# Attention with 16 heads: row-tiled scores, column-tiled mix and sums, one straight program

## The edit

The loop over groups becomes one straight program over all 64 units of a sublayer, with one barrier at its end. The preparation of a group (8 steps) is spread over the units of the group before, and goes, like the output projections, through one PSUM bank; only the first group's preparation stands ahead of the units. A unit now holds the four heads that lie in one block of 32 rows of the two blocks of queries. Keys are written twice instead of eight times (even and odd heads zeroed), and scores are products of 32 contracted rows on row tiles, the tiles of two units alternating, each writing a bank of its own. Values are padded to 32 columns, so that the mix is four products on four column tiles, which give the output already transposed; the sums over the probabilities come from four more such products with ones, and VectorE no longer reduces each unit. VectorE inverts the sums and scales once for a sequence, and the transposes of the output are gone. The transposed probabilities of a unit go through one bank instead of two. The columns of the weights are reordered on the host to match.

```diff
+    parity, ones_half, ident = C["parity16"], C.split("ones_half", 2), C["ident"]
+    RING, UNITS, PREP = 4, 4 * B, 8
+    LAST = UNITS + 9
     with ExitStack() as stack:
...
+xnT, qT, kT = sb("xnT", [P, KC, GT]), sb("qT", [P, 2, KC, GT]), sb("kT_by_parity", [P, 2, KC, 2, GT])
+v = sb("v_padded", [P, 2, GB, 2, 8, 32])
+sm, pT, mx = sb("probs", [P, RING, BANK]), sb("probsT", [P, 2, BANK]), sb("max", [P, RING, 4])
+rsum, oT = sb("sums_inverse_t", [P, D]), sb("oT", [P, 2, D])
...
+T, stage, O, sums = core.bank[4], core.bank[5], core.bank[6], core.bank[7]
...
+def stage_uses(t):
+    uses = []
+    if t % 16 in (0, 2, 3, 4, 6, 7, 8, 10) and t < UNITS - 16:
+        uses.append(("prepare", t // 16 + 1, (0, 2, 3, 4, 6, 7, 8, 10).index(t % 16)))
+    if t % 4 == 1 and t >= 9:
+        uses.append(("out", (t - 9) // 4, None))
+    return uses
...
+        def prepare(g, i):
+            n, e = stage_count("prepare", g, i), g % 2
+            source = ctxT[:, e] if cross else xnT
+            if n:
+                pe.wait_ge(s.staged_taken, n)
...
+        def scores(pair):
+            g, j = pair // 8, pair // 2 % 4
+            rows, e = (2 * (pair % 2), 2 * (pair % 2) + 1), g % 2
+            if pair % 8 == 0:
+                pe.wait_ge(s.staged_taken, prepared(g))
+            if pair >= 2:
+                pe.wait_ge(s.masked, 2 * pair - 2)
+            for c in range(KC):
+                for r in rows:
+                    p = slice(32 * r, 32 * r + 32)
+                    last = pe.matmul(core.bank[r][:, c * D:(c + 1) * D].rearrange("p (e k) -> p e k", e=2),
+                                     qT[p, e, c, j * P:(j + 1) * P], kT[p, e, c, :, j * P:(j + 1) * P], start=True,
+                                     stop=True, tile_position=(32 * r, 0))
+                    if c == KC - 1:
+                        last.then_inc(s.scores_ready, 1)
+        def turn(u):
+            pe.wait_ge(s.exped, u + 1)
+            if u:
+                pe.wait_ge(s.probsT_ready, u)
             for i in range(4):
+                last = pe.transpose(T[:, i * P:(i + 1) * P], sm[:, u % RING, i * P:(i + 1) * P], ident)
+            last.then_inc(s.probs_turned, 1)
+        def mix(u):
+            g, j, r = u // 16, u // 4 % 4, u % 4
+            b, half = r // 2, r % 2
+            pe.wait_ge(s.probsT_ready, u + 1)
+            if r == 0 and u:
+                pe.wait_ge(s.oT_ready, u // 4)
+            for to, by in ((O, None), (sums, ones_half[:, half, :])):
                 for c in range(KC):
+                    for e in range(2):
+                        q = 2 * c + e
+                        w = v[:, g % 2, j, half, 4 * c + 2 * b + e, :] if by is None else by
+                        last = pe.matmul(to[32 * q:32 * q + 32, b * P:(b + 1) * P], w,
+                                         pT[:, u % 2, q * P:(q + 1) * P], start=(half == 0), stop=(half == 1),
+                                         tile_position=(0, 32 * q))
+            last.then_inc(s.mixed, 1)
+        def project(n):
+            pe.wait_ge(s.staged_taken, stage_count("out", n))
+            pe.wait_ge(s.oT_ready, n + 1)
+            for b in range(2):
+                last = pe.matmul(stage[:, 0:D], oT[:, n % 2, b * P:(b + 1) * P], wout[:, b, :], start=(b == 0),
+                                 stop=(b == 1))
+            last.then_inc(s.staged, 1)
+        for i in range(PREP):
+            prepare(0, i)
+        scores(0), scores(1)
+        for t in range(LAST + 1):
+            if t % 2 == 0 and 2 <= t < UNITS - 2:
+                scores(t // 2 + 1)
+            if 0 <= t - 2 < UNITS:
+                turn(t - 2)
+            for kind, n, i in stage_uses(t):
+                if kind == "prepare":
+                    prepare(n, i)
+                elif n < B:
+                    project(n)
+            if 0 <= t - 3 < UNITS:
+                mix(t - 3)
...
+        def unit(u):
+            k, r = u % RING, u % 4
+            b = core.bank[r]
+            dve.wait_ge(s.scores_ready, u + 1)
+            if u >= RING:
+                dve.wait_ge(s.probs_turned, u - RING + 1)
+            if cross:
+                dve.tensor_reduce(mx[:, k, :], heads(b[:, :]), AX_X, ALU.max).then_inc(s.max_ready, 1)
+                dve.wait_ge(s.max_ready, u + 1)
+                dve.tensor_tensor(heads(sm[:, k, :]), heads(b[:, :]),
+                                  mx[:, k, :].unsqueeze(2).broadcast_to([P, 4, P]), ALU.subtract).then_inc(
+                    s.masked, 1)
+            else:
+                dve.tensor_tensor(heads(sm[:, k, :]), heads(b[:, :]),
+                                  C["causal"].unsqueeze(1).broadcast_to([P, 4, P]), ALU.add).then_inc(s.masked, 1)
+                dve.wait_ge(s.masked, u + 1)
+                dve.tensor_reduce(mx[:, k, :], heads(sm[:, k, :]), AX_X, ALU.max).then_inc(s.max_ready, 1)
+        def finish(n):
+            dve.wait_ge(s.mixed, 4 * n + 4)
+            dve.reciprocal(rsum[:, :], sums[:, 0:D]).then_inc(s.sums_inverse, 1)
+            dve.wait_ge(s.sums_inverse, n + 1)
+            if n >= 2:
+                dve.wait_ge(s.staged, stage_count("out", n - 2) + 1)
+            dve.tensor_tensor(oT[:, n % 2, :], O[:, 0:D], rsum[:, :], ALU.mult).then_inc(s.oT_ready, 1)
...
+        norm.apply_nth(dve, 0, 1, used=(s.staged, 2))
+        for i in range(PREP):
+            prepare(0, i)
+        for t in range(LAST + 1):
+            if t >= 7 and t % 4 == 3 and (t - 7) // 4 < B:
+                finish((t - 7) // 4)
+            if t < UNITS:
+                unit(t)
+            for kind, n, i in stage_uses(t):
+                if kind == "prepare":
+                    prepare(n, i)
+                    if i == 5 and n < GROUPS:
+                        norm.apply_nth(dve, n, (n + 1) % GROUPS)
+                elif n < B:
+                    add(n)
...
+        def turned(u):
+            act.wait_ge(s.probs_turned, u + 1)
+            if u >= 2:
+                act.wait_ge(s.mixed, u - 1)
+            act.copy(pT[:, u % 2, :], T[:, :]).then_inc(s.probsT_ready, 1)
+        for t in range(LAST + 1):
+            if t < UNITS:
+                exp(t)
+            if 0 <= t - 2 < UNITS:
+                turned(t - 2)
+            for kind, n, i in stage_uses(t):
+                if kind == "prepare":
+                    prepare(n, i)
+                    if i == 5 and n < GROUPS:
+                        norm.scalar_sd_nth(act, n)
...
+    c["parity16"] = q // 16 % 2 == np.arange(2)[None, :]
+    c["ones_half"] = np.arange(64)[None, :] // 16 % 2 == np.arange(64)[None, :] // 32
```

More of the change, by code:

```diff
@@ L211, in apply, with apply_nth, scalar_sd_nth @@
                               self.rstd[:, j:j + 1], ALU.subtract, ALU.mult).then_inc(s.xn_ready, 1)
+    def apply_nth(self, dve, n, g, used=None):
+        s, nb = self.s, self.nb
+        for j in range(nb):
+            dve.bn_stats(self.stats[:, j, :], self.source[:, g * nb + j:g * nb + j + 1, :]).then_inc(s.ln_stats, 1)
+        for j in range(nb):
+            dve.wait_ge(s.ln_stats, n * nb + j + 1)
+            dve.bn_aggr(self.mv[:, j, :], self.stats[:, j, :]).then_inc(s.ln_var, 1)
+        dve.wait_ge(s.ln_sd, n + 1)
+        dve.reciprocal(self.rstd[:, :], self.sd[:, :]).then_inc(s.ln_rstd, 1)
+        dve.wait_ge(s.ln_rstd, n + 1)
+        if used:
+            dve.wait_ge(*used)
+        for j in range(nb):
+            dve.tensor_scalar(self.xn[:, j, :], self.source[:, g * nb + j, :], self.mv[:, j, 0:1],
+                              self.rstd[:, j:j + 1], ALU.subtract, ALU.mult).then_inc(s.xn_ready, 1)
+    def scalar_sd_nth(self, act, n):
+        act.wait_ge(self.s.ln_var, (n + 1) * self.nb)
+        act.activation(self.sd[:, :], self.mv[:, :, 1], ACT.Sqrt, bias=self.core.eps[:, 0:1]).then_inc(self.s.ln_sd, 1)
     def scalar_sd(self, act):
@@ L409, in attention_16 @@
-        source = ctxT if cross else norm.xnT
-        PB = [core.bank[i] for i in (2, 3, 4, 5, 6, 7)]
-        def body(block, g):
+        s = core.signals(stack, *LN_SIGNALS, "v_zero", "staged", "staged_taken", "ctxT_even_in", "ctxT_odd_in", "bk_masked", "scores_ready",
+                         "masked", "max_ready", "shifted", "exped", "probs_turned", "probsT_ready", "mixed",
+                         "sums_inverse", "oT_ready", "y_biased")
+        norm = Norm(core, stack, s, turn=False, ahead=True)
@@ new lines, in stage_count, with prepared @@
+        def stage_count(kind, n, i=None):
+            if kind == "prepare":
+                if n == 0:
+                    return i
+                t = 16 * (n - 1) + (0, 2, 3, 4, 6, 7, 8, 10)[i]
+            else:
+                t = 4 * n + 9
+            return PREP + sum(len(stage_uses(e)) for e in range(t))
+        def prepared(g):
+            return stage_count("prepare", g, PREP - 1) + 1
+        for engine in (nc.tensor, nc.vector, nc.scalar, nc.gpsimd):
+            engine.wait_ge(core.weights_in[layer], 16)
@@ L414, in _ @@
```

(132 more changed lines are left out.)

99 lines of the change are left out of this document (31 added, 68 removed).

## The computation

```python
x = x + _L0_attn_ref(_layernorm(x, axis=-1), L0_attn_w_qkv, L0_attn_w_out)
...
# _L0_attn_ref: HIDDEN = 256, HEADS = 16, HEAD_DIM = 16
    qkv = x @ w_qkv
    qkv = qkv.reshape(b, s, 3, HEADS, HEAD_DIM)
    q, k, v = (qkv[:, :, 0], qkv[:, :, 1], qkv[:, :, 2])
    q = q / scale
    scores = jnp.einsum('bqhd,bkhd->bhqk', q, k)
    scores = jnp.where(causal_mask[None, None], scores, NEG)
    attn = jax.nn.softmax(scores, axis=-1)
    out = jnp.einsum('bhqk,bkhd->bqhd', attn, v).reshape(b, s, HIDDEN)
    return out @ w_out
...
# _L1_xattn_ref: the same without a mask, Q from x, K and V from the context,
# with a bias on Q, K, V and on the output
```

## Baseline

| Quantity | Value |
|---|---|
| Time, median of three runs | 4698.97 us (4696.94 to 4698.98) |
| Time of the profiled execution | 4682.29 us |
| Span of the profiled execution | 4680.1 us |
| PE (TensorE products) busy | 3747.2 us, 80% of the span |
| PEld (TensorE weight loads) busy | 2426.2 us, 52% |
| DVE (VectorE) busy | 2746.6 us, 59% |
| ACT (ScalarE) busy | 1750.3 us, 37% |
| POOL (GpSimd) busy | 853.1 us, 18% |
| Mean granted clock of TensorE | 0.876 of full speed |

### Profiler output for the unedited kernel

The page is one execution under the profiler, slowest core; times in us unless marked ns, Lnnn a source line. Parts: engine busy times, 40 slices in busy tenths (PEclk is TensorE's granted clock), DMA queues, the critical chain, the costliest instruction groups (busy, mean ns, idle before and its releaser), DMA issues. The chain is left out here.

```text
span 4680.1 us, 87071 instructions
## 1 busy us (share of the span) xinstructions
PE 3747.2 (80%) x35812; PEld 2426.2 (52%) x35812; DVE 2746.6 (59%) x5604; ACT 1750.3 (37%) x2978; POOL 853.1 (18%) x789
## 2 busy tenths in 40 slices
PE   7876887786988877579888788788888487978887
PEld 4543445454455444346656656556556354545555
DVE  6776755677244555531566566656556466766754
ACT  4433333343223333222343434334334244444432
POOL 2210000000024343200121111112112032322310
PEclk9986888897988886689899899899898699999988
DMA  1000000001010000100100000000000200000000
GB/s 56 0 31 11 0 12 0 28 4 45 0 55 0 0 27 0 63 0 0 42 2 3 2 3 2 2 3 2 2 3 2 102 1 0 0 0 0 0 0 18
DMA packets 15528, 61.33 MB, mean 13 GB/s; under 512 B 544, under 2 KB 11296, under 8 KB 13600
## 3 DMA queue, kind: packets, MB, share of 16 engines
q1 hardware_dynamic: 15264, 57.37, 3.2%
HBM read 55.27 MB, written 2.10 MB: 12 GB/s over the span
## 5 line engine op out<-in xcount | busy, mean ns | idle before, releaser
L2766 PE MATMUL bank<-l_xnT,weights_odd 128*128 128x512 f32 x512 | 247.9, 632 | 15.8 <-ACT l_qk_heads L2890 8.4
L1531 POOL TENSOR_TENSOR l_q_rotated<-l_q_rotated,l_q_rotation_part 128x512 f32<-128x512 f32 x32 | 40.0, 1272 | 1159.3 <-DVE l_q_rotation_part L1494 1158.7
L2851 POOL TENSOR_TENSOR l_halves_swapped<-l_halves_swapped,constants 128x512 f32<-128x512 f32 x128 | 147.7, 1154 | 388.8 <-ACT l_halves_swapped L2883 388.8
L354 POOL TENSOR_TENSOR l_att_probs<-l_att_probs,l_att_max 128x512 f32<-128x512 f32 x128 | 133.2, 1041 | 399.7 <-DVE l_att_max L326 399.7
L281 PEld LDWEIGHTS bank<-constants,l_att_probs 128*128 128x128 f32 x832 | 96.4, 144 | 180.3 <-ACT l_att_probs L380 85.2
L281 PE MATMUL bank<-constants,l_att_probs 128*128 128x128 f32 x832 | 136.4, 288 | 61.6 <-DVE l_att_probs L312 38.9
L380 ACT ACTIVATE l_att_probs<-l_att_probs 128x512 f32<-128x512 f32 x208 | 131.4, 632 | 145.1 <-POOL l_att_probs L354 108.4
L2538 ACT COPY l_off_diag_y_then_z<-bank 128x512 f32<-128x512 f32 x80 | 46.9, 586 | 365.9 <-PE bank L2271 300.4
L370 ACT COPY l_att_probsT<-bank 128x512 f32<-128x512 f32 x208 | 120.8, 581 | 150.5 <-PE bank L281 149.9
L2766 PEld LDWEIGHTS bank<-l_xnT,weights_odd 128*128 128x128 f32 x512 | 100.1, 203 | 137.5 <-issue 105.3
L2439 DVE TENSOR_TENSOR l_invT_blocks<-l_invT_blocks,bank 128x512 f32<-128x512 f32 x64 | 44.0, 688 | 215.8 <-PE bank L2282 215.8
(11 more groups left out here) (474 smaller groups left out, 9497.9 us busy)
## 6 DMA issues: line engine op xcount, KB each, us to landing
weights_odd<-in_weights_dram SPq DMA_DIRECT2D x1, 7314.0 KB, 20.4
weights_odd<-in_weights_dram SPq DMA_DIRECT2D x1, 7248.5 KB, 19.8
weights_even<-in_weights_dram SPq DMA_DIRECT2D x1, 4618.0 KB, 13.8
weights_even<-in_weights_dram SPq DMA_DIRECT2D x1, 4608.0 KB, 13.6
weights_odd<-in_ctx_dram SPq DMA_DIRECT2D x2, 2048.0 KB, 11.9
weights_even<-in_weights_dram SPq DMA_DIRECT2D x1, 3468.0 KB, 10.8
weights_even<-in_weights_dram SPq DMA_DIRECT2D x1, 3072.0 KB, 10.3
weights_odd<-in_weights_dram SPq DMA_DIRECT2D x1, 2132.0 KB, 8.6
```

Of the source, the lines that this page charges most:

```text
L354: pool.tensor_tensor(v, v, self.mx[:, u % R, :].unsqueeze(2).broadcast_to([P, 4, P]), ALU.subtract).then_inc(s.shifted, 1)
L2766: last = pe.matmul(out, a, b, start=(k == 0), stop=(k == KC - 1))
L2851: pool.tensor_tensor(by_seq(sw[:, n % 2, :]), by_seq(sw[:, n % 2, :]), table("rope128_sin"), ALU.mult).then_inc(s.rot_sin, 1)
```

## A guess before measuring

TensorE was taken to bound the attention units: 22 us first preparation, 64 units at 2.9 us and a 9 us tail make 217 us instead of 262, 45 us less, twice: 90 us, so 4610 us, range 4550 to 4675 us.

## Timing with the edit

The edit cost 0.74% of the run time.

The changed kernel took 4732.98 us (median of 5, 4725.66 to 4743.11) against 4698.97 us (median of 5, 4693.33 to 4709.65): ratio 1.0074, 95% interval 1.0058 to 1.0089, so 0.74% slower. Its profiled execution has a span of 4731.2 us and a mean granted clock of 0.860 (before: 4680.1 us and 0.876). The profiled execution of before was 17 us shorter than the median of its timed ones, so the two spans differ by more than the two medians.

What follows compares the result with a forecast made beforehand.

Steps and rivals of the forecast that it cites:

- 0.4 us of waits in 2.9 us a unit: Attention units: 2.5 us raised to 2.9 because VectorE and ScalarE wait in unit order for preparation products and finished mixes.
- 2.5 us of TensorE's work for a unit: Attention units: scores 34 us, mix with sums 45, transposes 42 and projections some 40, together 161 us a sublayer.
- the single staging bank and the single transpose bank: Attention units: the banks through which VectorE and ScalarE wait for preparation products and finished mixes; unit taken at 2.9 us.
- some 2 us a unit: VectorE in the attention units: its load once the sums leave it, with its share of preparation, so TensorE decides.
- sized its records by those inside a group: TensorE's score records: 0.53 us for 512 columns before, so 0.27 us for 256 columns and 0.13 us for 128.
- the strongest rival: Attention scores and mix: column and row tiles don't overlap, about 320 us a sublayer, kernel near 4810 us; slower overall 0.11.
- 34 forecast: Attention scores on TensorE: 256 records of 256 columns, two tiles abreast, 34 us a sublayer instead of 67.9.
- 45 forecast: Attention mix with sums on TensorE: 1024 records of 128 columns, four abreast, 34 us, 45 with loads and tile shape changes.
- 22 forecast: Start of each attention sublayer: 22 us of serial first preparation ahead of the 64 units.
- 262 us: Each of the two attention sublayers before the change: about 262 us, expected to become 217 us.

## Afterwards

### Why the prediction was wrong

**The outcome.** The forecast was 90 us faster; the kernel became 34 us slower. About 13 us of that are the two attention sublayers themselves (+28.5 and -15.8 us in the traces), and about 20 us come from the gated delta sublayer, which was not edited: the straight program makes TensorE's code 6022 instructions longer, and what stands behind it lies elsewhere in the pieces of 16384 bytes in which code is fetched.

**The main cause: VectorE's order.** The expected gain went into a ring of waits across VectorE, GpSimd, ScalarE and TensorE, which turns once for every sequence, four units of four heads. With nothing but VectorE's mask and maximum placed one unit earlier, so that they no longer stand behind the wait for an output projection, the changed kernel took 4645.17 us instead of 4732.98 (0.9884 of before instead of 1.0074), and four units took 10.30 us instead of 13.55. That is 88 of the 123 us between the forecast (4610) and the measurement; of the 35 us left, about 20 are the gated delta sublayer.

**The step that failed: 0.4 us of waits in 2.9 us a unit.** The prediction worked out 2.5 us of TensorE's work for a unit and added 0.4 us for waits within the order. Between the first and the last inversion of the first sublayer, 60 units, the changed kernel took 3.92 us a unit, TensorE busy for 2.97 and idle for 0.95 (a turn with nothing to prepare took 3.4 us a unit, one with a group's normalisation about 5.6). With VectorE's mask and maximum one unit earlier it took 2.97 us a unit, 2.52 busy and 0.45 idle. So the 0.4 us of waits became 0.95, and the 2.5 us of work 2.97, at the lower clock that came with the waits. The work was sized rightly for the whole clock, and 2.9 us could nearly be had, but not in the order as written. The fifth sublayer, where GpSimd is not in the ring, took 3.55 us a unit, and 3.10 with the order changed. The waits had been named, through the single staging bank and the single transpose bank, but as a surcharge on the fullest engine. They form a closed chain instead (reciprocal, mask, maximum, subtraction, exponential, copy, transposes, projection, and VectorE again), and a turn takes the sum of its links. VectorE, expected to have fallen below TensorE and so out of the reckoning, held up the others while it was busy 7.75 of the 13.55 us of a turn.

**A term without a row: the reciprocal.** The inversion of the sums was in VectorE's "some 2 us a unit" without a row. As busy time that figure was right (7.75 us for four units); what the inversion does as a link of the ring was not asked. One instruction now inverts 128x256 values, 64 times as many as one did before (128x4, 178 ns), and takes 1754 ns, where a copy of the same shape takes 421. With a copy in its place the kernel took 4657.26 us, 76 us less, of which 32 x 1.33 = 43 us are the instruction itself. The Trainium skill, page "VectorE: DVE Perf Modes", section "First, the fixed hardware budget", says that the reciprocal runs as an iterated division with a repeat count of 8; the trace agrees in kind, at 4.2 times the copy.

**The clock.** The prediction saw the granted clock fall to 0.75 between the groups of before, but it sized its records by those inside a group, where the clock was whole, and had no term for a fall inside the units. That is where it fell: in before the clock was 1.00 inside a group; in the ring it was 0.66 to 0.83 over ten microseconds even where nothing is prepared, and 95.6 us of the 235 us between first and last inversion of the first sublayer were at the lower of the two levels (1.2 GHz). Transposes that take 0.63 us then took 1.1. With VectorE one unit ahead 23.9 us were at the lower level (in the fifth sublayer 44.4 instead of 64.9), with the copy for the reciprocal 44.4 (and 13.7). When VectorE's order was changed, the units of both sublayers, first inversion to last, took 364.7 us instead of 448.5: 37 us less of TensorE's busy time, for the same records, and 47 us less of its idle time. Nearly half of what the order cost thus lies in the same records running slower. Before the fall at 250.14 us TensorE had waited 1.38 us for ScalarE's copy. That the waits bring the clock down is argued, not shown: both runs with less idle time spent less time at the lower level, but not in proportion (in the fifth sublayer 25.4 us idle went with 44.4 us at the lower level, and 27.1 us idle with 13.7), and nothing was tried that changes one alone.

**What was right.** Tiles of 32 rows and of 32 columns overlap, against the strongest rival: scores took 40.7 us (34 forecast) and mix with sums 48.0 (45 forecast, 137 if they did not overlap). At the whole clock a unit's 16 records of mix and sums take 0.64 us, 41 us for 64 units; the 7 us above that go with the clock. The start of the first sublayer took 25 us from its first product to the first scores (22 forecast). The prediction took each sublayer of before at 262 us; cut by their instructions they were 263.8 and 281.3.

**The untouched sublayer.** No reading of the two attention sublayers could have given these 20 us. 134 more instructions at the start of TensorE's program, and nothing else, made the kernel before 0.62% slower (29 us), 10.8 us of it the instructions themselves; 122 more in the changed kernel, which bring what the change adds to 24 whole pieces, gave back 14 us net. With the first, four stalls of TensorE ahead of the gate products appeared (8.8 us); with the second, the changed kernel's four (6.2 us) vanished. A transfer of 16384 bytes of instructions began 0.3 to 1.1 us ahead of each of the changed kernel's four stalls, and all eight stalls ended 2.3 to 2.6 us after such a transfer began. That TensorE waits for this transfer is argued from that, not shown by a record: transfers begin every 3.3 to 3.9 us around these stalls anyway, and each one's packet had landed 1.2 to 1.6 us before the stall ended. That moving the code makes the stalls come and go is shown, at the two places tried. The stalls are 6 to 9 us; the rest of the 18 to 21 us may be the clock, which was at its lower level for 302.6 us of this sublayer in the changed kernel, 299.2 with the code of before moved, and 285.5 with the changed kernel's code moved back. But without the stalls it was 244.6 us in one execution of the kernel before and 278.8 with the new constants added, so these figures scatter, and how the stalls would bring the clock down was not isolated. The first suspicion, that the two new constants moved others to worse addresses, fell: with them alone in the kernel before the time was 1.0001 of before.

### What to carry to other kernels

When work moves from a reduction on each unit to a batch on every fourth, follow one whole turn through all engines in program order, and add up the links: an engine that is half idle sets the pace when its next useful instruction stands behind a wait for the slowest path. Put the producer's work (here mask and maximum) ahead of the waits for consumers (here the output's addition) before counting on an engine's busy time. Where the turn leaves TensorE idle, price its records at the lower clock too. And when a change makes a program longer, look at every sublayer behind it: time may come or go in code that nobody touched.

### What the runs showed of the hardware that was not expected

- The place of TensorE's code within its 16384-byte pieces was worth 18 to 21 us of 4700. The Trainium skill, page "Runtime: NRT & Kernel Launch", section "Instruction fetch mechanics", says that instructions come in blocks of 16 KiB and that crossing a boundary is "mostly hidden"; the block size agrees with the transfers here, but four stalls of TensorE in this sublayer, 6.2 us in all (1.25 to 2.12 us each), came and went with the place of the code.
- Two operations that read constants through a repeated 32-column pattern took 170 ns longer when the constants lay 264 bytes further: GpSimd's product with levels32 1318 to 1488 ns (median), VectorE's subtraction from ident32 1466 to 1636 ns. They were off the path. Why the address matters was not tried.
- Waits on a semaphore that is met are not free: at the start of TensorE's program they began 106 ns apart (median). 134 of them made the first product of the kernel before 10.8 us later and its first sublayer 10.8 us longer, as part of them ran while TensorE had to wait anyway; 122 made the first product of the changed kernel 9.6 us later and its first sublayer 6.7 us longer.
